# Six local-attention layers: passes written out, layers in a loop with announced back edge, next K, Q, V weights loaded in the last pass

**Profile.** How to read it: one execution, slowest core, us unless ns; L and a number is a source line. 1 busy time by engine, 2 the same in 40 slices (tenths; PEclk the granted TensorE clock), 3 DMA queues, 4 the chain that set the end, 5 groups by cost and what they waited for, 6 DMA issues and landing times.

```text
span 5907.2 us, 162346 instructions
## 1 busy us (share of the span) xinstructions
PE 5563.4 (94%) x51848; PEld 3300.2 (56%) x51848; DVE 3640.7 (62%) x8009; ACT 4018.5 (68%) x10790; POOL 2651.1 (45%) x2280
## 2 busy tenths in 40 slices
PE   5999999999999969999999999999999999999997
PEld 2444444444444446666666666666666666666665
DVE  3666666666666546665666666666666566666664
ACT  2555555555544548887888788877888788878886
POOL 2211122111211046665666556655666566656663
PEclk9999999999999989999999999999999999999999
DMA  3343333433334133333333333333333333333332
GB/s 79 64 76 59 63 56 72 76 62 63 56 68 70 28 117 98 100 99 101 100 96 100 97 106 97 96 101 106 97 96 97 107 98 95 96 110 97 96 96 79
DMA packets 146289, 512.26 MB, mean 87 GB/s; under 512 B 31996, under 2 KB 48252, under 8 KB 127404
## 3 DMA queue, kind: packets, MB, share of 16 engines
q1 hardware_dynamic: 144300, 506.02, 32.8%
q10 hardware_dynamic: 1536, 0.40, 0.0%
HBM read 223.41 MB, written 30.68 MB: 43 GB/s over the span
## 4 chain that ended last, share of the span: by engine, by line
PE 44%; ACT 12%; issue 5%; DVE 2%; ACTq 0%; POOL 0%; DMA 0%; SPq 0%; DVEq 0%; POOLq 0%
PE b_qk L1433 9%; PE b_c L1474 6%; PE b_o L1392 5%; PE b_pt L1372 5%; ACT probs L1135 5%; PE b_sc L1360 4%; PE b_nv L1408 3%; PE b_qk L1444 3%; PE b_sc L1351 2%; ACT L1174 2%; ACT L78 2%; PE b_c L1504 2%; PE b_nv L1504 1%; ACT ln_n L1100 1%; PE b_c L1479 1%
## 5 line engine op out<-in xcount | busy, mean ns | idle before, releaser
L441 ACT ACTIVATE eT<-b_e 128x512 f32<-128x512 f32 (+1 forms) x1664 | 907.7, 594 | 966.4 <-PE b_e L759 961.0
L1135 ACT ACTIVATE probs<-b_sc,nb,rq 128x96 f32<-128x96 f32 (+1 forms) x3072 | 1324.7, 449 | 21.0 <-DVE nb L1268 19.8
L514 DVE CUSTOM_DVE_ANT_0 junk<-b_s,mq 128x1024 bf16<-128x1024 f32 (+1 forms) x1024 | 1000.4, 991 | 447.6 <-PE b_s L741 422.2
L1063 POOL TENSOR_TENSOR probs<-probs,rsums 128x512 f32<-128x512 f32 (+1 forms) x768 | 716.7, 933 | 716.2 <-DVE rsums L1204 708.2
L1259 DVE TENSOR_REDUCE b_sc<-b_sc 128x4 f32<-128x512 f32 (+1 forms) x768 | 486.4, 633 | 804.7 <-PE b_sc L1360 804.5
L1122 ACT ACTIVATE probsT<-b_pt 128x512 f32<-128x512 f32 x768 | 456.1, 594 | 564.3 <-PE b_pt L1372 558.8
L1433 PE MATMUL b_qk<-xs,weights 128*128 128x256 f32 x3072 | 751.5, 388 | 71.8 <-POOL xs L1055 40.2
L755 PE MATMUL b_e<-mk,identb 128*128 128x512 bf16 (+1 forms) x1664 | 654.6, 393 | 45.7 <-DMA q_op<-mp 34.1
L759 PE MATMUL b_e<-q_op,k_op 75*128 75x256 bf16 (+1 forms) x3328 | 658.5, 280 | 0.0
L1433 PEld LDWEIGHTS b_qk<-xs,weights 128*128 128x128 f32 x3072 | 561.8, 193 | 162.4 <-ACT sq L1149 49.4
L1135 ACT ACTIVATION_READ_ACCUMULATOR probs<-b_sc,nb,rq 128x1 f32 x3072 | 643.5, 209 | 0.9 <-issue 0.9
(11 more groups left out here) (133 smaller groups left out, 8343.8 us busy)
## 6 DMA issues: line engine op xcount, KB each, us to landing
rot_p<-rot_s SPq DMA_DIRECT2D x768, 256.0 KB, 2.4
rkb<-rk_scr SPq DMA_DIRECT2D x192, 512.0 KB, 6.2
k_op<-k_scr SPq DMA_DIRECT2D x576, 100.1 KB
v<-v SPq DMA_DIRECT2D x192, 256.0 KB, 3.7
k_scr<-kp SPq DMA_DIRECT2D x48, 400.2 KB, 3.4
ctxT<-in_ctx SPq DMA_DIRECT2D x17, 800.5 KB, 19.9
weights<-in_ffn_w SPq DMA_DIRECT2D x24, 512.0 KB, 5.3
q_op<-q_scr SPq DMA_DIRECT2D x144, 64.0 KB
```

The costliest lines, as they stand in the source:

```text
L441: nc.scalar.activation(eT[0:n, g % 2, i * 512:(i + 1) * 512], b_e[i][0:n, :], ACT.Exp).then_inc(s["e_ready"], 1)
L514: nc.vector.tensor_tensor_reduce(junk[:, half, 0:n], b_s[u % 2][:, 0:n], mq[:, p, qt, half * 1024:half * 1024 + n], 1.0, LOWEST, ALU.add, ...
L1063: nc.gpsimd.tensor_tensor(pu, pu, rsums[:, u % 2, :].unsqueeze(2).to_broadcast([P, 4, w]), ALU.mult).then_inc(s["pn_ready"], 1)
L1135: last = nc.scalar.activation(probs[:, t, k % 2, 2 * e + h, c0:P], b_sc[:, 512 * e + h * w:512 * e + (h + 1) * w], ACT.Exp, bias=nb[:, k % ...
```

**Old kernel.**

| what | before |
|---|---|
| time, median of three | 5908.12 us |
| the profiled execution: its time, its span | 5908.96 us, 5907.2 us |
| TensorE matmul busy | 5563.4 us (94%) |
| VectorE, ScalarE, GpSimd busy | 3640.7, 4018.5, 2651.1 us |
| rotary tables made by GpSimd: first, last of six times | 2104.2, 5213.9 us |
| DMA, mean of the 16 engines' busy share (main queue) | 32.8% |
| mean granted TensorE clock | 0.976 |

**Computes.**

```python
x = x + tanh(g_xattn) * cross_attention(layernorm(x), ctx, ctx, mask, ...)   # 16 sequences of 256 x 128, 1601 keys
y = layernorm(x)
for i in range(6):
    y = attn_layer(shift_tokens(y), Wqkv[i], q_scale[i], k_scale[i], Wo[i]) + y
    y = ffn_layer(shift_tokens(y), ln_g[i], ln_b[i], W1[i], b1[i], W2[i], b2[i]) + y
x = x + tanh(g_ffn) * y

def attn_layer(x, Wqkv, qs, ksc, Wo):          # 16 heads of 64, windows of 32
    q, k, v = split(x @ Wqkv)                  # 128 -> 3 x 1024
    q, k = l2norm(q) * qs, l2norm(k) * ksc
    q = q * cos * scale + rotate_half(q) * sin * scale
    k = k * cos / scale + rotate_half(k) * sin / scale
    return local_attention(q, k, v) @ Wo
```

**Modification.** Every layer's twelve inner passes are written out. The loop over layers 1 to 5 gets the hinted back edge, on all engines. The loads of scales and of K, Q, V weights for the next layer move from the layer's start into its last pass (`begin == LAST`), between that pass's own DMAs. GpSimd makes the next tables at step 7 of the last pass and no longer at the layer's start. After the last layer a layer of zeros is loaded in the same way (arrays one layer longer), and the end waits for those loads.

```diff
+LAST = 3
             def whole_layer(layer, before):
                 iteration(row(layer, 2, 0), row(layer, 1, 1), row(layer, 0, 0), before, 2)
                 iteration(row(layer, 3, 1), row(layer, 2, 0), row(layer, 1, 1), row(layer, 0, 0))
-                with hinted_loop(nc, eng, 1, NB // 2 - 1) as i:
-                    b = 2 * i
+                for b in range(2, NB - 2, 2):
                     iteration(row(layer, b + 2, 0), row(layer, b + 1, 1), row(layer, b, 0), row(layer, b - 1, 1))
-                    iteration(row(layer, b + 3, 1), row(layer, b + 2, 0), row(layer, b + 1, 1), row(layer, b, 0))
+                    iteration(row(layer, b + 3, 1), row(layer, b + 2, 0), row(layer, b + 1, 1), row(layer, b, 0),
+                              LAST if b == NB - 4 else None)
...
-            with eng.Fori(1, DEPTH) as layer:
+            with hinted_loop(nc, eng, 1, DEPTH) as layer:
...
             def layer_start(layer):                      # SyncE
                 here[0] = layer
-                if not isinstance(layer, int):
-                    last = layer * NB - 1
-                    wait_apart(sp, sp_passed, s["qk_done"], count("qk_done", last, 8))
-                    load_scales(layer)
-                    load(PART_K, layer)
-                    load(PART_Q, layer)
-                    wait_apart(sp, sp_passed, s["v_done"], count("v_done", last, 4))
-                    load(PART_V, layer)
...
                     for i in range(3):
                         swap(i)
+                        if i == 1 and begin == LAST:
+                            load_scales(layer + 1)
+                            wait_apart(sp, sp_passed, s["qk_done"], count("qk_done", n, 4))
+                            load(PART_K, layer + 1)
...
                     swap(3)
+                    if begin == LAST:
+                        wait_apart(sp, sp_passed, s["qk_done"], count("qk_done", n, 8))
+                        load(PART_Q, layer + 1)
                     wait_apart(sp, sp_passed, s["rk_out"], count("rk_out", n, 32))
...                                                      # (rkb loads, then the two loads of v's middle)
+                    if begin == LAST:
+                        wait_apart(sp, sp_passed, s["v_done"], count("v_done", n, 4))
+                        load(PART_V, layer + 1)
...
             def layer_start(layer):                      # GpSimd
-                pool.wait_ge(scales_in, 16 * layer + 16)
-
-                wait_apart(pool, pool_passed, s["rotc_ready"], count("rotc_ready", layer * NB, 0))
+                here[0] = layer
+                if isinstance(layer, int):
+                    pool.wait_ge(scales_in, 16)
+                    scale_tables()
+
+            def scale_tables():
                 for i, col in enumerate((P_Q, P_Q, P_K, P_K)):
                     nc.gpsimd.tensor_scalar(rot_tab[:, i, :], rot_raw[:, i, :], par_a[:, col:col + 1], 1.0,
                                             ALU.mult, ALU.mult).then_inc(tab_ready, 1)
...
                     if A and 5 <= k <= 6:
                         scale_keys(k - 5)
+                    if begin == LAST and k == 7:
+                        pool.wait_ge(scales_in, 16 * here[0] + 32)
+                        wait_apart(pool, pool_passed, s["rotc_ready"], count("rotc_ready", A[0], 8))
+                        scale_tables()
```

More of the change, by code:

```diff
@@ L1001, in _ @@
             sp.dma_start(out, xT[:, :, :]).then_inc(out_sent, 16)
+            sp.wait_ge(scales_in, 16 * DEPTH + 16)
+            for part in (PART_K, PART_Q, PART_V):
+                sp.wait_ge(part_in[part], 16 * DEPTH + 16)
             sp.wait_ge(out_sent, 16)
@@ L1016, in _ @@
             pool.wait_ge(consts_in, 16 * N_CONSTS)
+            here = [None]
             def layer_start(layer):
-                pool.wait_ge(scales_in, 16 * layer + 16)
-                wait_apart(pool, pool_passed, s["rotc_ready"], count("rotc_ready", layer * NB, 0))
+                here[0] = layer
[3 more added lines that the diff above has]
+            def scale_tables():
                 for i, col in enumerate((P_Q, P_Q, P_K, P_K)):
@@ L1647 @@
                           L0_xattn_b_k, L0_xattn_w_v, L0_xattn_b_v, L0_xattn_w_o, L0_xattn_b_o)
-    arrays.update(ffn_w=layer_weights(L0_ffn_Wqkv, L0_ffn_Wo, L0_ffn_W1, L0_ffn_W2),
-                  ffn_vec=layer_vectors(L0_ffn_q_scale, L0_ffn_k_scale, L0_ffn_ln_g, L0_ffn_ln_b, L0_ffn_b1, L0_ffn_b2),
+    arrays.update(ffn_w=one_more(layer_weights(L0_ffn_Wqkv, L0_ffn_Wo, L0_ffn_W1, L0_ffn_W2)),
+                  ffn_vec=one_more(layer_vectors(L0_ffn_q_scale, L0_ffn_k_scale, L0_ffn_ln_g, L0_ffn_ln_b, L0_ffn_b1,
+                                                 L0_ffn_b2)),
                   rot=rotary_tables(), lmask=local_constants(),
```

**Outcome.** New time over old: 0.9954, so close to no change.

The kernel takes 5895.22 us (median of 17 runs) against 5921.49 us for the kernel before (17 runs beside them): a ratio of 0.9954, 95% interval 0.9943 to 0.9965. That is 26 us less. The three runs of the kernel before from which the prediction started are the first three of its 17; their median of 5908.12 us is 13 us lower. One of the changed kernel's 17 runs (7086.1 us at a granted clock of 0.719) was disturbed and is not in the ratio.

What follows compares the result with a forecast made beforehand. TensorE was taken to bound the local attention, with the time to be won at five layer boundaries. From 5908 us, 49 came off and 6 were added for costs: about 5865 us, range 5842 to 5890.

Steps and rivals of the forecast that it cites:

- within 1%: Whole kernel: a time within 1% of the kernel before, given a chance of 0.73.
- What bounds the kernel and where the time is to be won: Local attention: TensorE bounds it, and the time to be won lies at the five layer boundaries, 49 us off the path.
- the wait for xs: Five layer boundaries: TensorE waits 19.9 us for xs, removed if the scales come in early.
- the issue: Unannounced back edge: 17.1 us of TensorE "issue", 4.42 us of it at the one shown; the hint should remove nearly all.
- the slow matmuls: After the boundary gap: eight matmuls take 3.77 us for 1.89; with small groups 2.5 us a boundary, 12 us in all.
- the hint removes nearly all of the 17.1 us of issue: Back edge of the layer loop: with the hint, nearly all of TensorE's 17.1 us of issue should go.
- the parts can be summed: Layer boundaries: wait for xs, issue and slow matmuls were added as separate savings, 49 us together.
- writing the passes out brings little by itself: Inside a layer: no gap seen at two inner back edges, so writing the passes out should bring little by itself.
- The cost of what is added: Last passes, with moved loads and tables: 1 us each, and some for longer code, 5 to 8 us together.
- the way to the other side: Straight code fetched throughout: 0.8 us of TensorE issue in each of 80 passes, 64 us, giving about 5929 us.
- The base: The time of the kernel before from which the forecast started, 5908 us.

**Why the prediction was wrong.**

The prediction said 5865 us with a range of 5842 to 5890; the time is 5895.2 us, outside. The direction was right, and so was "within 1%", with a gain of 26 us for the 43 forecast.

The main cause of the outcome: the K, Q, V weights, scales and tables of the next layer are ready when the next layer begins, so that its first pass no longer waits for xs (19.9 us at the five boundaries before, 0.7 after); but the jump back at the end of a layer still stops TensorE (17.0 us at four back edges before, 10.0 after), and the straight code costs 0.12 to 0.25 us in every pass. With the loads put back to the layer's start alone, the other two parts kept, the kernel took 5926.26 us against 5925.63 for the kernel before: the whole gain is gone. In the local attention, from the first to the last group of W2 matmuls (the second feed-forward half, once a pass), that kernel takes 3688.0 us and the changed one 3653.7, so that the early loads are worth 34 us in this form (30 us by the timed ratios, 1.0005 and 0.9954). By themselves, with the inner loop and the plain back edge kept, they are worth 9 us.

- **What bounds the kernel and where the time is to be won.** Said: at the five layer boundaries, where 49 us could go. The place holds, the size doesn't: the five boundaries took 242.6 us, 50.6 us more than five passes of 38.4 us, and gave back 35.8 us. Of the three terms the wait for xs gave 19.2 us for 19.9 forecast, the issue 7.0 for 17.1, and the slow matmuls with all that is left 9.6 for 12.
- **That the hint removes nearly all of the 17.1 us of issue, and the slow matmuls behind it.** This is the step that failed. TensorE still stops 2.27 to 2.66 us at each hinted back edge, 10.0 us in all; at the one looked at it then runs at a mean granted clock of 0.76 for 7 us, another 1.7 us. The four later boundaries keep 13.9 us over a pass of 38.4 us (42.25, 40.76, 42.42 and 42.04). With the layer loop written out, the four fell to 39.7 us on average, which shows that it was the back edge. Without the hint they are 44.2 us, so it took 2.3 us from each and not 4 or more. The Trainium skill says in "Runtime: NRT & Kernel Launch", section "Instruction fetch mechanics", that a taken branch to code outside the window held at the time forces a fetch before execution can go on. The traces agree in that TensorE stops at each back edge, 4.42 us at a plain one and 2.50 us at the same one hinted, and not with the layer loop written out; that the time goes into a fetch no run shows.
- **That the parts can be summed.** The prediction added the wait for xs and the issue as separate losses, each with its own remedy. They stood one behind the other, but the second was only what was left of a wait that ran beside the first: with the passes written out and the hint, but late loads, the stops at the four back edges fell from 17.0 to 10.2 us and the waits for xs behind them rose from 13.0 to 19.7 us. With the hint alone the kernel took 1.0010 of the time before; with the early loads alone 0.9984; with all parts 0.9954. As the change has all parts, adding them does not explain the miss.
- **That writing the passes out brings little by itself.** Only half right. It costs time inside the layer: 460.9 us for 459.5 in twelve passes, 7 us in five layers, and 3 us in layer 0. But it had to be there: with the inner loop put back for ten of the twelve passes, its exit came two passes ahead of the boundary and stopped TensorE for 0.90 to 2.42 us in layers 1 to 5, the back edge stopped it for 4.4 us in spite of the hint, the four later boundaries rose to 45.7 us, and the kernel took 0.9993 of the time before.
- **The cost of what is added**, 5 to 8 us with about 1 us in each last pass. The first boundary, which has no back edge, takes 39.32 us, 0.9 us over a pass, which is what was said for a last pass with the tables and the later loads of rkb (the keys' factors, which GpSimd multiplies in). GpSimd's waits for rkb rose from 60.8 to 100.1 us in all. With written-out passes and late loads they are 87.7 us, so most of the rise came with the straight code and not with the moved loads; how much of it TensorE felt wasn't measured. The cost of longer code was taken too low: 10 us in the passes, and 2 us at the end, where two kernels with nearly the same code differ by 3 us. It was named as the way to the other side with 0.8 us for each of 80 passes; 72 were written out, and it is 0.12 us a pass in layers 1 to 5 (1.4 over twelve) and 0.25 us in layer 0 (3.0 over twelve).
- **The base.** The three runs of the kernel before had a median 13 us under that of the 17 runs. On that base the forecast of 43 us less would have been 5878 us, and the range 5855 to 5903, in which 5895.2 us lies: that the time fell outside the range is the base as much as the mechanism. The rest is the terms above. In the local attention the traces show 24.4 us for the 43: 13.2 less than forecast from the boundaries, 10.1 of it the issue, and 5.4 more than was allowed for in the passes and at the end.

**What to carry to other kernels.**

Where two waits run side by side, a remedy for the shorter one alone shows almost nothing (here the hint, 1.0010 of the time before), and a wait in the trace is only what another wait has left of it: undo or do each part by itself before it is judged. In this kernel a back edge with a hint still stopped TensorE for 2.3 to 2.7 us, and the exit of an inner loop for up to 2.4 us; where that exit fell on the plain back edge itself, it added nothing (4.2 us a back edge with and without an inner loop). Compare phases by a landmark inside them (here one group of matmuls per pass) when another phase varies by more than the effect sought, and learn from kernels that share code how well each distance repeats: here passes do to some hundredths of a microsecond, boundaries to 1 or 2 us.

**What the runs showed of the hardware.**

- Straight code is not free even without a stop. The same pass takes 38.24 or 38.34 us in a two-pass loop whose code needs no instruction packets, 38.38 us mostly when written out inside the layer loop, and 38.50 us when written out with constants for all counts (layer 0, and all layers without the layer loop). In some straight passes one ScalarE instruction starts late behind its producer; this one stands in a pass that took 38.68 us and not 38.38:

```profile
3202.89 0.72 ACT L1122 ACTIVATE rn_k<-ln_n,eps_c 128x512 f32<-128x512 f32 x1 [0.41 <-ACT ln_n L1115]
```

In the kernel before the same instruction shows no such wait. That a fetch delayed it, and the pass with it, fits with the packets, but was not tested; nor why passes with constants are slower than those with register counts.

- Whether a hint helps depends on what stands around it: 2.3 us a back edge in straight code (44.2 to 41.9 us), nothing with two written-out passes between an inner loop's exit and the back edge (44.7 without, 45.7 with the hint). With the inner loop ending at the back edge itself the hint shortened three of four stops to 3.1 to 3.4 us. The reason stays open. The Trainium skill says in "Runtime: NRT & Kernel Launch", section "Instruction fetch mechanics", that prefetch is purely sequential; no run here shows what is fetched ahead at an exit or with the hint.
